# Four input slots refilled in batches of three blocks, stores of four fields, and another layout of W

## The diff under test

There are four input slots, and all four are loaded at the start. From then on, after the last store of every third block, the loads of the next three blocks are issued together (6 MB). A store is of four fields (32 KB in each partition, 4 MB in all) from four buffers, issued when two multiplies are done; the multiplies keep their size. The one-field first store and the cut first loads are gone, and the first store is issued behind the loads of W and of four blocks. W is loaded in two halves, in runs of 2 KB, into the last of the product buffers, and each half is transposed as a whole before the fields that use it.

```diff
-    IN_SLOTS = 2
+    IN_SLOTS = 4
+    PHASE = IN_SLOTS - 1
     FIELDS = 2
-    OUT_SLOTS = 8
-    CHUNK = FIELDS * FE
+    OPS = GROUP // FIELDS
+    OUT_SLOTS = 4
+    ROUNDS = GROUPS // OUT_SLOTS
+    CHUNK = GROUP * FE
...
-    w_dram = W.rearrange("(g s) (h r) e -> (s h) g (r e)", s=GROUP, r=D_ROWS)
-    out_dram = out.rearrange("(n p) (c r) e -> n c p (r e)", p=P, c=CHUNKS)
+    w_dram = W.rearrange("(g s) (h r) e -> g (s h) (r e)", g=W_PARTS, r=W_RUN)
+    out_dram = out.rearrange("(n p) (c r) e -> n c p (r e)", p=P, c=GROUPS)
...
-            trip(0, True, True)
-            with sp.Fori(1, TRIPS - 1) as t:
-                trip(t, False, True)
-            trip(TRIPS - 1, False, False)
+            load_w(0)
+            load_a(0)
+            load_w(1)
+            load_b(0)
+            for n in range(1, IN_SLOTS):
+                load_a(n)
+                load_b(n)
+
+            loads_issued = IN_SLOTS
+            for n in range(BLOCKS):
+                for c in range(GROUPS):
+                    sp.wait_ge(multiplied, (n * GROUPS + c + 1) * OPS)
+                    sp.dma_start(out_dram[n, c, :, :],
+                                 products[:, c % OUT_SLOTS, :]).then_inc(stored[c % OUT_SLOTS], 16)
+                if n % PHASE == PHASE - 1 and loads_issued < BLOCKS:
+                    sp.wait_ge(a_transposed, (n + 1) * GROUPS)
+                    for m in range(loads_issued, min(loads_issued + PHASE, BLOCKS)):
+                        load_a(m)
+                        load_b(m)
+                    loads_issued += PHASE
...
+                    for g in range(GROUPS):
+                        slot = g % OUT_SLOTS
+                        dve.wait_ge(projected, n * GROUPS + g + 1)
...
+                        if not (first and g < OUT_SLOTS):
+                            dve.wait_ge(stored[slot], 16 * (n * ROUNDS + g // OUT_SLOTS))
+                        for q in range(OPS):
...
+                            nc.vector.tensor_tensor(o, p_part, b_all, ALU.mult).then_inc(multiplied, 1)
```

More of the change, by code:

```diff
@@ L28, in bass_field_pair_products @@
     BLOCKS = BATCH // P
-    IN_SLOTS = 2
+    IN_SLOTS = 4
+    PHASE = IN_SLOTS - 1
     TRIPS = BLOCKS // IN_SLOTS
     BANK = 512
-    GROUP = BANK // P
+    GROUP = 4
     GROUPS = F // GROUP
     PROJ_SLOTS = 4
-    W_ROWS = P // GROUP
-    D_ROWS = E // W_ROWS
     FIELDS = 2
-    CHUNKS = F // FIELDS
-    GROUP_CHUNKS = GROUP // FIELDS
-    OUT_SLOTS = 8
-    CHUNK = FIELDS * FE
+    OPS = GROUP // FIELDS
+    OUT_SLOTS = 4
+    ROUNDS = GROUPS // OUT_SLOTS
+    CHUNK = GROUP * FE
+    W_PARTS = 2
+    W_FIELDS = F // W_PARTS
+    W_BLOCKS = P // W_FIELDS
+    W_RUN = E // W_BLOCKS
+    W_PER_BANK = BANK // P
+    W_BANKS = W_RUN // W_PER_BANK
     a_dram = A.rearrange("(n p) f e -> n p (f e)", p=P)
     b_dram = B.rearrange("(n p) f e -> n p (f e)", p=P)
-    w_dram = W.rearrange("(g s) (h r) e -> (s h) g (r e)", s=GROUP, r=D_ROWS)
-    out_dram = out.rearrange("(n p) (c r) e -> n c p (r e)", p=P, c=CHUNKS)
+    w_dram = W.rearrange("(g s) (h r) e -> g (s h) (r e)", g=W_PARTS, r=W_RUN)
+    out_dram = out.rearrange("(n p) (c r) e -> n c p (r e)", p=P, c=GROUPS)
     with ExitStack() as ctx:
@@ L59, in bass_field_pair_products @@
         ident = sb("ident", [P, P])
-        w_in = sb("w_in", [P, GROUPS, D_ROWS * E])
         w_t = sb("w_t", [E, F, E])
@@ L65, in bass_field_pair_products, with w_in @@
         products = sb("products", [P, OUT_SLOTS, CHUNK])
+        def w_in(g, r):
+            col = (g * W_RUN + r) * E
+            return products[:, OUT_SLOTS - 1, col:col + E]
         w_psum = [pb(f"w_psum{i}", [E, BANK]) for i in range(2)]
@@ L72, in bass_field_pair_products @@
         ident_ready = sem("ident_ready")
[L73 to L76, removed]
+        w_loaded = [sem(f"w_loaded{g}") for g in range(W_PARTS)]
         a_loaded = [sem(f"a_loaded{s}") for s in range(IN_SLOTS)]
@@ L84, in bass_field_pair_products @@
         multiplied = sem("multiplied")
-        first_field_multiplied = sem("first_field_multiplied")
-        first_field_stored = sem("first_field_stored")
         stored = [sem(f"stored{s}") for s in range(OUT_SLOTS)]
@@ L100, in _ @@
         def _(sp):
[L101 to L124, removed]
@@ L128, in _ @@
[L128 to L133, removed]
@@ L134, in _, with load_w @@
[L134 to L137, removed]
-            trip(0, True, True)
-            with sp.Fori(1, TRIPS - 1) as t:
-                trip(t, False, True)
-            trip(TRIPS - 1, False, False)
-            sp.wait_ge(first_field_stored, 16)
+            def load_w(g):
+                col = g * W_RUN * E
+                sp.dma_start(products[:, OUT_SLOTS - 1, col:col + W_RUN * E],
+                             w_dram[g, :, :]).then_inc(w_loaded[g], 16)
@@ new lines, in load_a, with load_b @@
+            def load_a(n):
+                sp.dma_start(a_in[:, n % IN_SLOTS, :], a_dram[n, :, :]).then_inc(a_loaded[n % IN_SLOTS], 16)
+            def load_b(n):
+                sp.dma_start(b_in[:, n % IN_SLOTS, :], b_dram[n, :, :]).then_inc(b_loaded[n % IN_SLOTS], 16)
+            load_w(0)
[6 more added lines that the diff above has]
+            loads_issued = IN_SLOTS
@@ L143, in _, with copy_w @@
             for s in range(OUT_SLOTS):
-                sp.wait_ge(stored[s], 16 * (BLOCKS * CHUNKS // OUT_SLOTS))
+                sp.wait_ge(stored[s], 16 * BLOCKS * ROUNDS)
         @block.scalar
         def _(act):
[L148 to L155, removed]
+            def copy_w(i):
+                g, j = i // W_BANKS, i % W_BANKS
+                r0 = j * W_PER_BANK
+                act.wait_ge(w_transposed, i + 1)
+                nc.scalar.copy(
+                    w_t[:, g * W_FIELDS:(g + 1) * W_FIELDS, :].rearrange(
+                        "e s (h r) -> e r s h", r=W_RUN)[:, r0:r0 + W_PER_BANK],
+                    w_psum[i % 2][:, :].rearrange("e (r s h) -> e r s h", r=W_PER_BANK, s=W_FIELDS),
+                ).then_inc(w_copied, 1)
@@ L156, in group, with copy_a @@
+            def copy_a(k, g, first):
                 act.wait_ge(a_transposed, k + 1)
@@ L163, in trip @@
                     for g in range(GROUPS):
-                        group((t * IN_SLOTS + s) * GROUPS + g, g, first_trip and s == 0)
+                        first = first_trip and s == 0
+                        if first and g % (GROUPS // W_PARTS) == 0:
+                            part = g // (GROUPS // W_PARTS)
+                            for j in range(W_BANKS):
+                                copy_w(part * W_BANKS + j)
+                        copy_a((t * IN_SLOTS + s) * GROUPS + g, g, first)
             trip(0, True)
@@ L171, in _, with transpose_w, transpose_a @@
         def _(pe):
[L174 to L182, removed]
+            def transpose_w(part):
+                pe.wait_ge(w_loaded[part], 16)
+                for j in range(W_BANKS):
+                    i = part * W_BANKS + j
+                    if i >= 2:
+                        pe.wait_ge(w_copied, i - 1)
+                    for q in range(W_PER_BANK):
+                        last = nc.tensor.transpose(w_psum[i % 2][:, q * P:(q + 1) * P],
+                                                   w_in(part, j * W_PER_BANK + q), ident[:])
                     last.then_inc(w_transposed, 1)
-                    if g < 2:
-                        pe.wait_ge((a_first_loaded, a_loaded[0])[g], 16)
+            def transpose_a(g, s):
                 for q in range(GROUP):
@@ L191, in transpose_group, with project @@
                 last.then_inc(a_transposed, 1)
-            def project_group(k, g, first):
+            def project(k, g, first):
                 if first:
-                    pe.wait_ge(w_copied, g + 1)
+                    pe.wait_ge(w_copied, (g // (GROUPS // W_PARTS) + 1) * W_BANKS)
                 pe.wait_ge(a_copied, k + 1)
                 if not first or g >= PROJ_SLOTS:
-                    pe.wait_ge(multiplied, (k + 1 - PROJ_SLOTS) * GROUP_CHUNKS)
+                    pe.wait_ge(multiplied, (k + 1 - PROJ_SLOTS) * OPS)
                 for q in range(GROUP):
@@ L207, in trip @@
                 for s in range(IN_SLOTS):
+                    first = first_trip and s == 0
+                    if first:
+                        transpose_w(0)
+                        pe.wait_ge(a_loaded[0], 16)
                     for g in range(GROUPS):
-                        transpose_group((t * IN_SLOTS + s) * GROUPS + g, g, s, first_trip and s == 0)
+                        if first and g == GROUPS // W_PARTS:
+                            transpose_w(1)
+                        transpose_a(g, s)
                         if g == GROUPS - 1 and not (last_trip and s == IN_SLOTS - 1):
                             pe.wait_ge(a_loaded[(s + 1) % IN_SLOTS], (t + (s + 1) // IN_SLOTS) * 16 + 16)
-                        project_group((t * IN_SLOTS + s) * GROUPS + g, g, first_trip and s == 0)
```

(17 more changed lines are left out.)

## The program it belongs to

```python
proj = jnp.einsum('bfe,fde->bfd', inputs_A, W)
p = proj[:, :, None, :] * inputs_B[:, None, :, :]
return p.reshape(B_, F_ * F_, E_)        # 2048 x 1024 x 64
```

## Where the time went without the edit

| what | value |
|---|---|
| measured time, median of 3 | 1358.94 us (1358.54 to 1361.59) |
| span of the profiled execution | 1354.7 us |
| busy: VectorE | 1129.5 us (83%) |
| busy: TensorE matmul | 381.2 us (28%) |
| busy: ScalarE | 78.5 us (6%) |
| share of the 16 DMA engines, hardware queue | 99.6% |
| bytes moved by the queue | 570.97 MB (read 34.08 MB, written 536.87 MB from or to HBM) |
| chain that ended last | stores 77%, VectorE's multiplies 17% |

### Profiler output for the unedited kernel

One profiled execution on the slowest core, in us unless ns is written; L12 is line 12 of the kernel. 1 busy time (PEld: TensorE's weight loads), 2 busy tenths in 40 slices (PEclk: granted clock), 3 DMA queues, 4 the chain that ended last, 5 costly groups with the idle time before them and its releaser, 6 DMA issues.

```text
span 1354.7 us, 5238 instructions
## 1 busy us (share of the span) xinstructions
PE 381.2 (28%) x1552; PEld 298.1 (22%) x1552; DVE 1129.5 (83%) x257; ACT 78.5 (6%) x137; POOL 0.7 (0%) x6
## 2 busy tenths in 40 slices
PE   6333322323223232232222322223222332223200
PEld 4222212212222122222222222222222222222200
DVE  7999979879798897988979789797897978979980
ACT  2100000000000000000000000000000000000000
POOL 0000000000000000000000000000000000000000
DMA  9999999999999999999999999999999999999996
GB/s 375 432 402 430 430 426 431 418 432 431 421 430 417 431 431 424 432 417 432 431 421 432 415 432 429 425 432 413 432 429 427 432 414 433 427 425 431 432 431 278
DMA packets 42968, 571.07 MB, mean 422 GB/s; under 512 B 4688, under 2 KB 5840, under 8 KB 6224
## 3 DMA queue, kind: packets, MB, share of 16 engines
q1 hardware_dynamic: 42960, 570.97, 99.6%
HBM read 34.08 MB, written 536.87 MB: 421 GB/s over the span
## 4 chain that ended last, share of the span: by engine, by line
DMA 77%; DVE 17%; issue 2%; PE 0%; SPq 0%; ACT 0%; DVEq 0%
DMA out_dram<-products 77%; DVE products L248 17%; DMA w_in<-in_L_rec_W_dram 0%; PE proj L201 0%; DVE products L246 0%; SPq L118 0%; PE t_psum L189 0%; PE w_psum L181 0%; ACT a_t L159 0%; SPq L129 0%; DVEq L233 0%; DVEq L236 0%
## 5 line engine op out<-in xcount | busy, mean ns | idle before, releaser
L248 DVE TENSOR_TENSOR products<-proj,b_in 128x4096 f32<-128x4096 f32 (+1 forms) x256 | 1127.3, 4415 | 180.3 <-DMA out_dram<-products 180.1
L201 PE MATMUL proj<-w_t,a_t 64*128 64x64 f32 x1024 | 250.7, 423 | 893.4 <-DVE products L248 889.0
L201 PEld LDWEIGHTS proj<-w_t,a_t 64*128 64x128 f32 x1024 | 227.6, 325 | 950.7 <-DVE products L248 758.4
L159 ACT COPY a_t<-t_psum 64x512 f32<-64x512 f32 x128 | 74.1, 579 | 1170.5 <-PE t_psum L189 1170.5
L189 PE MATMUL t_psum<-ident,a_in 128*64 128x128 f32 x512 | 135.7, 418 | 1.6 <-DMA a_in<-in_r_inputs_A_dram 1.6
L189 PEld LDWEIGHTS t_psum<-ident,a_in 128*64 128x64 f32 x512 | 69.0, 158 | 26.4 <-DMA a_in<-in_r_inputs_A_dram 2.0
L246 DVE TENSOR_TENSOR products<-proj,b_in 128x2048 f32<-128x2048 f32 x1 | 2.3, 2292 | 10.0 <-PE proj L201 10.0
L181 PE MATMUL w_psum<-ident,w_in 128*64 128x128 f32 x16 | 5.0, 417 | 6.8 <-DMA w_in<-in_L_rec_W_dram 6.8
L152 ACT COPY w_t<-w_psum 64x256 f32<-64x256 f32 x8 | 3.1, 384 | 25.1 <-PE w_psum L181 25.1
L181 PEld LDWEIGHTS w_psum<-ident,w_in 128*64 128x64 f32 x16 | 1.5, 142 | 7.6 <-issue 5.7
L152 ACT ACT_TABLE_LOAD x1 | 1.3, 1283 | 0.7 <-PEq L266 0.7
## 6 DMA issues: line engine op xcount, KB each, us to landing
out_dram<-products SPq DMA_DIRECT2D x255, 2048.0 KB, 34.6
a_in<-in_r_inputs_A_dram SPq DMA_DIRECT2D x15, 1024.0 KB, 36.9
b_in<-in_r_inputs_B_dram SPq DMA_DIRECT2D x15, 1024.0 KB, 39.1
out_dram<-products SPq DMA_DIRECT2D x2, 1024.0 KB, 8.3
b_in<-in_r_inputs_B_dram SPq DMA_DIRECT2D x2, 512.0 KB, 5.1
a_in<-in_r_inputs_A_dram SPq DMA_DIRECT2D x1, 896.0 KB, 10.0
w_in<-in_L_rec_W_dram SPq DMA_DIRECT2D x1, 448.0 KB, 8.3
a_in<-in_r_inputs_A_dram SPq DMA_DIRECT2D x1, 128.0 KB, 4.3
```

The source lines that it names most:

```text
L159: nc.scalar.copy(a_t[:, g % 2, :], t_psum[g % 2][:]).then_inc(a_copied, 1)
L201: last = nc.tensor.matmul(proj[g % PROJ_SLOTS][:, q * E:(q + 1) * E], a_t[:, g % 2, q * P:(q + 1) * P], w_t[:, g * GROUP + q, :], start=Tr ...
L248: nc.vector.tensor_tensor(o[:, r0:FIELDS], p_chunk[:, r0:FIELDS], b_all[:, r0:FIELDS], ALU.mult).then_inc(multiplied, 1)
```

## Forecast, written ahead of the run

Bound by DMA: 571.07 MB at 431 GB/s take 1325 us, and shortfalls the other 30 of the 1354.7 us span. Savings of some 8 us (2 to 14) gave 1351 us, between 1342 and 1358.

## On the chip

Change in run time: -1.6%.

The kernel after the change took 1337.28 us (median of 4 runs, 1336.93 to 1337.80), the kernel before beside it 1358.74 us (4 runs, 1356.14 to 1361.59). The ratio is 0.9844, with a 95% interval of 0.9826 to 0.9862: 21 us faster, where some 8 were forecast and the range ended at 1342. The profiled execution of before was the shortest of its runs, so the two spans, 1354.7 and 1336.0 us, differ by 18.7 us only.

A forecast was written before the change was run, and what follows sets the result against it.

The forecast's parts named there:

- the longer runs: Stores in longer runs: little gain, since 8 KB loads already move as fast as 16 KB stores.
- 2 us by the byte: Loads among stores: twelve instead of fourteen save 2 us if a dip is paid by the byte.
- three losses: Shortfalls against 431 GB/s, together 30 us: first slice 4.4, last slice 12.0, dips between them 13.2.
- The tail is left as it is: End of the kernel: the last slice, at 278 GB/s, loses 12.0 us; no saving was claimed there.
- Loads among stores lose per change between the two: Dips at mixed loads: if paid per change, four are left at 1 to 2.2 us each, saving 4 to 9 us.
- the 1 us foretold: Start: W in longer runs and no cut loads give perhaps 1 us of the first slice's 4.4.
- The forecast's way of ending slower: Late first store, about 4 us, and fast engines dry at four batches, 2 us each: 1364 us, chance of slower 0.09.

The follow-up runs named there:

- single loads: Kernel after, but one block's loads issued after each block's stores (12 times 2 MB) instead of three blocks' after every third: 1339.99 us, ratio to before 0.9865.

## Looking back

### Why the forecast was wrong: three steps

The direction was right and the size was not: about 8 us were forecast, 1351 us, and the kernel went from 1358.7 to 1337.3 us. No single part carries the 21 us. Put in one after the other, four input buffers with loads still two blocks ahead took 6.7 us off, loading all four blocks before the first store 3.1, stores of 4 MB with the new start and layout of W nothing (0.6 us slower), runs of 32 KB 9.2, and batches of three blocks 2.7. So the main cause of the gain is two things of about equal weight, the four input slots (9.8 us) and the 32 KB runs with the batches (11.9 us together, either one alone 8 to 9). The forecast put next to nothing on either: the longer runs "should bring little", and the slots counted only as two loaded blocks fewer among the stores, 2 us by the byte.

Two measures are needed for the reasons. A store ends with 16 separate landings, which its semaphore counts; the lag is the time from the mean landing of the last store to its slowest, and the span less the lag is the mean engine's end. In the profiled executions the span fell by 18.7 us, 14.8 of them at the mean engine and 3.9 in the lag. Along the same chain of parts the mean engine gained 0.5, 1.7, 3.9, 7.5 and 1.2 us, and the lag went from 10.8 to 5.7, 5.0, 9.4, 8.6 and 7.0. So the 32 KB runs work on all engines, and the four slots mainly on the slowest.

The forecast took three losses from the rates of the profile's slices: 4.4 us in the first slice, 13.2 in the dips at the loads, 12.0 in the last slice. It then judged each of them, and the length of the runs.

1. *Longer runs should bring little, because 8 KB loads move as fast as 16 KB stores.* This step failed. It set loads at 426 GB/s in a window of 5 us beside stores at 431 in one of 10, and a difference of half a per cent can't be read there; half a per cent of 1250 us of stores is 6 us. Over 80 us of stores alone the window shows it: 433 GB/s with 32 KB runs, 431 with 16 KB. A packet of 16 KB takes 611 ns and one of 32 KB 1213, not 1222. With only the runs put back to 16 KB, stores and batches as they are, an undisturbed 4 MB store lands every 9.725 us in place of 9.685; that is 5.0 us over 128 stores, and half as many stores give 1.2 more. The loads among the stores lose less as well when the stores are larger: with 14 batches 6.0 us beside 4 MB stores in 32 KB runs against 10.1 beside 2 MB ones. In time, 16 KB runs cost 3.7 us with batches of three and 9.2 with single loads. The Trainium skill, DMA: Bandwidth & Descriptors, section "Why small descriptors are slow (HBM only)", names a fixed overhead of about three cycles for each packet and works it out for one of 256 bytes, where it is 27%. The trace agrees that a packet has a fixed part, about 9 ns here; whether it is those cycles no run shows. That it is still worth microseconds at 16 KB is what the runs add.

2. *The tail is left as it is.* This step failed too. The last slice was read as a fixed cost. It is the lag of the slowest of 16 DMA engines: the last store's landings were 15.1 us apart before, and 8.8 us after. The lag behind the mean engine fell from 10.85 to 6.95 us, 3.9 of the 18.7 us between the profiled executions. It is made along the way. In the kernel before, the first and the last landing of a store were 2 to 3 us apart during the first 100 us, and then further apart from load to load. In the kernel after it grows another way: in 94 of the 123 intervals without loads the slowest landing came some 0.08 us late, and over all of these intervals the lag grew by 7.4 us, while the four batches took 0.7 back. The lag answers to the input buffers: with four buffers and loads still two blocks ahead, the mean engine ended only 0.5 us earlier and 14 blocks were still loaded among the stores, but the lag was 5.7 us and the kernel 6.7 us faster. With loads cut in 24 pieces it was 13.5 us, against 8.6 with 12 pieces. Moving the input tiles to another place in SBUF left it at 9.5 and the time unchanged (ratio 0.9999, 0.9989 to 1.0008). Why two more buffers make the engines end closer together was not found.

3. *Loads among stores lose per change between the two, so four batches in place of fourteen save 4 to 9 us, and if it goes by the byte 2.* The size was right, the reason was not, so that the size came out is in part luck. In the intervals between landings that hold a batch, this loss fell from 10.1 to 4.3 us on the mean engine. But with 12 batches it was 5.4: between four and twelve the number hardly matters, and undoing the batches alone cost the kernel 2.7 us. Two blocks fewer among the stores are worth 1.3 us of it (10.2 to 8.9), stores of 4 MB with the new start 2.6 (8.9 to 6.4), longer runs 0.9 (6.4 to 5.4), and the batches 1.2. At 24 batches of half a block the number does matter: the kernel took 11 us more than with 12, 6.3 of them at the mean engine and 4.9 in the lag.

What held: the bytes and the multiply (4.4 us) are unchanged, the queue is full all along (99.6% before and after), and the start gained about the 1 us foretold (375 to 392 GB/s in the first slice, 1.4 us at 431). The forecast's way of ending slower had two halves. That the first store would come after the loads had run out is real, but not with four slots: with stores of 32 KB put into the kernel before, which loads two blocks at the start, the DMA engines' share fell to 0.71, 0.92 and 0.86 between 15 and 30 us and 3.5 us were lost; with four blocks loaded first it stayed at 1.01, 1.06 and 0.99. That is one reason why 32 KB runs gave only 6.6 us there. That the fast engines would run dry at each batch, because a buffer is freed only by the slowest, was not seen in the kernel after (share 0.97 to 1.05 from 250 to 290 us, at its first batch); with 24 batches, where the engines were up to 21.6 us apart, it was, once (0.90 and 0.87 for 10 us).

Each part's value in time is the difference of two medians. In each step of the chain but the third the runs of the two kernels don't overlap, so the signs are sure, but the runs of one kernel spread by up to 3.3 us, and more in the kernel before. The values also hang on the lag, which differs from kernel to kernel (3.0 to 13.5 us) without a law that these runs show, and which is known for one execution of each. The mean engine's gains are steadier and nearly add up: longer runs gave 7.5 us with single loads and 7.8 with batches, batches 1.2 with long runs and 1.0 with short ones.

### What to carry to other kernels

In a kernel bound by DMA, read the number of packets beside the bytes, and the rate of an undisturbed stretch as long as can be found: half a per cent of the whole run (6 us here) is worth more than a dip that is easy to see (1 to 2 us). Read the last slice as the spread of the DMA engines, built up over the run, and not as a fixed cost of ending; a change that leaves the mean engine alone can move the time by several microseconds there. Measure a part both on the kernel before and by taking it out of the kernel after: here 32 KB runs gave 6.6 us the one way and 3.7 the other, because the start and the lag of the slowest engine answered differently.

### What the runs showed of the hardware that was not expected

- A fixed part of a packet is visible at 16 KB: 611 ns against 1213 for 32 KB (both stores), and 309 for 8 KB (loads), which puts 7 to 9 ns on each.
- The DMA engines drift apart under one queue by up to 21.6 us while stores and loads alternate in small pieces, and the end waits for the last of them; between the kernels here the lag at the end was 3.0 to 13.5 us.
- In the kernel after, the slowest of the 16 landings came every 9.760 us in undisturbed stretches, the others every 9.681; with 16 KB runs in the same stores and batches all came every 9.72 to 9.73. What made one engine slower, if it was one, was not found.
